# Moving the second half of a bias table's load, addition, mask and copies to a later place

**Profile.** The page is one execution under the profiler, slowest core; times in us unless marked ns, Lnnn a source line. Parts: engine busy times, 40 slices in busy tenths (PEclk is TensorE's granted clock), DMA queues, the critical chain, the costliest instruction groups (busy, mean ns, idle before and its releaser), DMA issues.

```text
span 486.9 us, 8478 instructions; the slowest of 8 cores (480.0 to 486.9 us)
## 1 busy us (share of the span) xinstructions
PE 430.0 (88%) x3082; PEld 186.4 (38%) x3082; DVE 331.1 (68%) x595; ACT 264.6 (54%) x386; POOL 137.7 (28%) x222
## 2 busy tenths in 40 slices
PE   6686867588999899999999969999999999989992
PEld 5354523323444544544444434334333323322131
DVE  3897899977888855743665286778778676676132
ACT  4653243377778685464255335412222787879971
POOL 4377630002434430200410431564343213030011
PEclk9786759779999999999999978999999999999997
DMA  7766469420503000000000541767152100000000
GB/s 204 258 195 192 137 149 321 167 68 11 123 5 66 4 3 1 1 3 0 0 1 0 159 101 53 204 196 159 31 176 81 64 4 1 2 3 1 2 22 22
DMA packets 30512, 38.81 MB, mean 80 GB/s; under 512 B 3516, under 2 KB 24896, under 8 KB 29568
## 3 DMA queue, kind: packets, MB, share of 16 engines
q1 hardware_dynamic: 29416, 37.76, 27.8%
q10 hardware_dynamic: 1056, 0.52, 0.4%
HBM read 27.98 MB, written 10.09 MB: 78 GB/s over the span
## 4 chain that ended last, share of the span: by engine, by line
PE 43%; issue 6%; ACT 5%; DVE 5%; POOL 4%; DMA 3%; SPq 0%; POOLq 0%; DVEq 0%; ACTq 0%
PE PS L622 7%; PE PS L817 5%; PE PS L742 4%; PE PS L596 4%; PE PS L754 4%; PE PS L806 4%; PE PS L807 3%; PE PS L569 3%; ACT probs L937 3%; DVE nmax L1122 2%; PE PS L553 2%; PE PS L709 1%; PE PS L548 1%; PE PS L775 1%; PE PS L743 1%
## 5 line engine op out<-in xcount | busy, mean ns | idle before, releaser
L1122 DVE TENSOR_REDUCE nmax<-PS 128x2 f32<-128x1024 f32 (+3 forms) x152 | 171.9, 1163 | 30.0 <-PE PS L583 14.1
L937 ACT ACTIVATE probs<-PS 128x1024 f32<-128x1024 f32 (+1 forms) x160 | 143.2, 939 | 56.0 <-DVE PS L1139 38.8
L569 PE MATMUL PS<-kst,qst 48*128 48x512 bf16 (+3 forms) x384 | 63.2, 350 | 19.6 <-ACT probs L937 7.5
L596 PE MATMUL PS<-qst,kst 50*128 50x512 bf16 (+3 forms) x384 | 55.1, 337 | 8.5 <-ACT probs L937 4.0
L622 PE MATMUL PS<-probs,vb 128*9 128x512 f32 (+3 forms) x512 | 55.2, 514 | 2.7 <-ACT probs L937 1.5
L1434 POOL TENSOR_SCALAR_AFFINE_SELECT probs<-probs 128x256 f32<-128x256 f32 x64 | 25.3, 409 | 83.4 <-ACT probs L937 82.5
L1139 DVE TENSOR_TENSOR PS<-PS,biasT 128x512 f32<-128x512 f32 x64 | 36.6, 623 | 12.7 <-PE PS L596 12.6
L1323 POOL TENSOR_TENSOR st<-st,const 128x4 f32<-128x4 f32 x34 | 23.9, 712 | 75.5 <-ACT zb L950 49.0
L569 PEld LDWEIGHTS PS<-kst,qst 48*128 48x128 bf16 x384 | 19.7, 97 | 59.6 <-issue 19.2
L596 PEld LDWEIGHTS PS<-qst,kst 50*128 50x128 bf16 x384 | 15.2, 94 | 60.5 <-issue 21.6
L1451 POOL TENSOR_TENSOR t<-t,biasT 128x512 f32<-128x512 f32 x22 | 27.9, 1272 | 35.3 <-DVE t L1300 25.8
(11 more groups left out here) (255 smaller groups left out, 600.5 us busy)
## 6 DMA issues: line engine op xcount, KB each, us to landing
biasT<-scratch_weights SPq DMA_DIRECT2D x64, 128.0 KB, 3.6
qst<-scratch_parts SPq DMA_DIRECT2D x24, 192.0 KB, 3.5
kst<-scratch_parts SPq DMA_DIRECT2D x24, 192.0 KB, 4.6
biasT<-in_rel_t SPq DMA_DIRECT2D x2, 1024.0 KB, 10.0
scratch_parts<-q SPq DMA_DIRECT2D x5, 384.0 KB, 4.2
scratch_parts<-k SPq DMA_DIRECT2D x5, 384.0 KB, 3.6
scratch_parts<-q SPq DMA_DIRECT2D x5, 256.0 KB, 4.2
scratch_parts<-k SPq DMA_DIRECT2D x5, 256.0 KB, 2.3
```

The costliest lines, as they stand in the source:

```text
L569: mm = nc.tensor.matmul(PS[:, place + i, c - keys:c], stack_of(m.qst, i)[:, s, hl // 2, qt * 128:(qt + 1) * 128], stack_of(m.kst, i)[:, s, ...
L596: mm = nc.tensor.matmul(PS[:, ring + i, c:c + T - q0], stack_of(m.kst, i, ROWS + MAX_PARTS)[:, u % 2, hl // 2, kt * 128:(kt + 1) * 128], s ...
L937: act.activation(probs[:, n % 4, :, 0:w], PS[:, r:r + 2, 0:w], ACT.Exp, scale=1.0 if a == 0 else RSQ8).then_inc(free, 2)
L1122: dve.tensor_reduce(m.nmax[:, s, qt].rearrange("p (n i) -> p i n", i=2) [:, :, heads[0] // 2:heads[-1] // 2 + 1], PS[:, place:place + 2, 0 ...
```

**Old kernel.**

| | before |
|---|---|
| time, median of 3 runs | 490.01 us (489.61 to 491.4) |
| profiled execution, its own time | 488.93 us |
| span of its slowest core (of all: 480.0 to 486.9) | 486.9 us |
| TensorE matmul busy | 430.0 us (88%) |
| VectorE busy | 331.1 us (68%) |
| ScalarE busy | 264.6 us (54%) |
| GpSimd busy | 137.7 us (28%) |
| mean granted TensorE clock of that core | 0.935 |

**Computes.**

```python
x = L0_attn_x                                   # (16, 512, 128)
xn = _layernorm(x)
x = x + _L0_attn_ref(xn, ...) + _L0_ffn_ref(xn, ...)
xn = _layernorm(x)
x = x + _L1_attn_ref(xn, ...) + _L1_ffn_ref(xn, ...)

def _L0_attn_ref(x, Wq, Wk, Wv, Wo, rel, ln_gamma, ln_beta):
    x0, xn = x, _layernorm(x, ln_gamma, ln_beta)
    q = proj(Wq) / math.sqrt(DH)                # 16 heads of 8
    k = proj(Wk)
    v = proj(Wv)
    scores = jnp.einsum('bhid,bhjd->bhij', q, k)
    dist = jnp.clip(i[:, None] - i[None, :], 0, 128)
    scores = scores + rel[:, dist][None]
    scores = jnp.where(causal[None, None], scores, -jnp.inf)
    attn = softmax(scores)
    return x0 + (attn @ v) @ Wo.T
```

**Patch.** The load of the table's second half moves from the opening loads to behind batch 0's first stack load. Its addition (VectorE) and mask (GpSimd) move from batch 1's `xn` to batch 1's `k1`, and its bf16 copies (VectorE and ScalarE) from batch 1's `q1` to batch 1's `v1`. The first half stays as it was, and unit 3, where the second half is first read, comes after all of these.

```diff
-BIAS_AT = {item: n for n, item in enumerate(i for i in ORDER if i[0] == "xn")}
-COPIED_AT = {("v0", 0): 0, ("q1", 1): 1}
+BIAS_AT = {("xn", 0): 0, ("k1", 1): 1}
+COPIED_AT = {("v0", 0): 0, ("v1", 1): 1}
 ...
             sp.dma_start(sinT, rope_sin).then_inc(sem["rope_in"], 16)
-            load_bias(1)
 ...
                     load_stack(b, 0, 1)
+                    if b == 0:
+                        load_bias(1)
 ...
                 if item in COPIED_AT:
                     copy_bias(nc.vector, COPIED_AT[item]).then_inc(sem["bias_max"], 1)
+                if item in BIAS_AT and kind != "xn":
+                    above_far(BIAS_AT[item])
 ...
                     normalise(m, m.xn, m.xt, m.S[0], e["xn"])
-                    above_far(BIAS_AT[item])
+                    if item in BIAS_AT:
+                        above_far(BIAS_AT[item])
 ...
-                elif item in BIAS_AT:
+                elif item in BIAS_AT and kind == "xn":
                     causal_bias(BIAS_AT[item])
 ...
                 elif kind in ("q1", "k1"):
+                    if item in BIAS_AT:
+                        causal_bias(BIAS_AT[item])
                     freed(pool, item)
```

**Forecast.** The prediction took VectorE to set the opening's pace, with gains bounded by batch 1's first stack; 1.64 + 1.41 - 0.65 = 2.4 us, taken as 2.0 on 490.0, gave 492.0 us, range 488.7 to 494.3.

**Outcome.** New time over old: 1.0068, so slower.

The changed kernel takes 494.14 us (median of 4 runs) beside 489.85 us for the kernel before; the ratio is 1.0068, 95% interval 1.004 to 1.0095, which is about 3.3 us slower (0.0068 x 489.85; by the interval 2.0 to 4.7 us). One of the changed kernel's four runs (503.37 us) was slow, with a lower clock on one die, and is left out of the ratio; the difference of the two medians, 4.3 us, lies inside the interval. The profiled execution took 494.27 us, and its slowest core spans 492.2 us.

A forecast was written before the change was run, and what follows sets the result against it.

The forecast's parts named there:

- the sum: Whole kernel: addition 1.64 us plus copies 1.41 us, less 0.65 us back in the opening, gives 2.4 us of loss.
- The work taken out early buys next to nothing: Opening, 22 to 37 us: removing VectorE's 2.28 us addition and 1.4 us of copies mostly turns into waiting for batch 1's first stack.
- Up to 0.65 us comes back: Batch 1's query and key parts: VectorE could start at 28.6 instead of 29.25 us, unless the table's queued megabyte eats the gain.
- The addition costs 1.64 us: At about 56.7 us, behind the wait: the 2.28 us addition returns, 0.64 us of idle absorbs part, 1.64 us remain.
- GpSimd's mask delays the second stack of batch 1: GpSimd masks behind the late addition before rotating batch 1's keys; second stack some 2.5 us later, but it has slack.
- The copies cost 1.41 us: At about 85 us: the moved copies fall in a nearly full VectorE and cost 1.41 us there.
- Some of it is absorbed in TensorE's waits: Last step of the forecast: TensorE's own waits absorb part of the 2.4 us, so 2.0 us on 490.0 is taken.
- within 0.5%: Whole kernel: time changes by no more than 0.5%, chance 0.50; slower by over 0.5% had 0.38, faster 0.12.

**Why the prediction was right, and where it missed.**

The main cause is this: VectorE's addition and copies stood ahead of a wait for batch 1's first stack, where they cost nothing, and were moved behind it, where they cost. Both halves were measured. With the early addition shrunk to one column of 256, the kernel took the same time (ratio 1.0004, 0.9986 to 1.0021). With the addition and its mask alone moved to their new place it was 2.3 us slower (1.0046, 1.0029 to 1.0063), and with the copies alone at their new place also 2.3 us (1.0047, 1.003 to 1.0064); the same copies put just ahead of the wait cost nothing (0.9982, 0.9957 to 1.0006). The whole change cost 3.3 us (1.0068, 1.004 to 1.0095). Two kernels that should have won the addition's cost back did not do so in the time: the changed kernel with the addition put back ahead of the wait (1.0064, 1.0041 to 1.0088) and with the late addition shrunk to one column (1.0054, 1.0026 to 1.0082). In their traces VectorE was 1.8 and 1.7 us less late than with the whole change at 168 us, and most of that went to a lower TensorE clock around 180 us (last section).

The time, 494.14 us, lies only 0.16 us inside the upper end of the range, 494.3. Three terms of the sum were too favourable, all in the same direction, so it is in part luck that the range held.

*The work taken out early buys next to nothing, since all wait for batch 1's first stack.* Right. TensorE's wait for that stack grew from 2.42 to 4.60 us on the slowest cores, and VectorE's ahead of its first row maximum from 1.27 to 3.42 us.

*Up to 0.65 us comes back, as batch 1's parts start sooner, unless the table's megabyte eats it.* The sum counted it as a gain, and it was a loss. The parts did not start sooner: VectorE waited 2.72 us for ScalarE ahead of them and began them at 29.17 us on the slowest core, against 29.25 on that of before. The stack was not earlier but later: in the three kernels with the load behind the first stack, batch 1's stack load was issued at 38.1 to 38.4 us, in the six with the load in the opening at 36.5 to 37.3 us. The stores that this stack load waits for (384 KB ones) took 4.6 to 5.9 us from issue to landing on four cores of the changed kernel, and 3.0 to 3.3 us on the same cores before. The Trainium skill, DMA: Bandwidth & Descriptors, section "Issuing engines are not separate DMA queues", says that DMAs initiated by ScalarE, SyncE or GpSimd run on the same 16 DMA engines and interleave; the longer landings agree with that, though no run shows which packets stood in whose way. By the row maximum ahead of the moved addition, at 55 us, VectorE was 0.8 us late. In the time no cost of the load was seen: with the load back in the opening, and all else as changed, the kernel took 494.96 us (ratio 1.008, 1.0064 to 1.0097). In the trace VectorE was then 4.1 us late at 168 us, against 4.7 us with the whole change.

*The addition costs 1.64 us, after 0.64 us of idle time has absorbed the rest.* The mechanism was right and the size too small: the stretch of VectorE around it grew from 11.97 to 14.28 us, by 2.3 us (medians over the cores). On core 0 the addition itself, less the idle time, made 1.5 us of that, near the forecast. The missing 0.7 us came by a path that the prediction had seen and called harmless. It said that GpSimd's mask delays the second stack of batch 1, which has slack. But GpSimd waits for the late addition before it masks, and ScalarE, in its order, makes the parts of the keys that GpSimd rotates behind the mask before the first exponentials. So the exponentials and the matmuls behind them came 2.8 us later on core 0, counted from the row maximum ahead of the addition, and VectorE waited 1.67 us for these matmuls, where it had not waited; 1.1 us of that is offset, as two short VectorE instructions ahead of the wait took 0.4 us in place of 1.4. With the addition done early and the mask left late, the wait was gone and the stretch took 11.78 us. The addition's own length was no surprise: 2.28 us in both places; the Trainium skill, VectorE: DVE Perf Modes, section "The TRN2 errata — SBUF-src ops pay a fixed extra latency per instruction", gives (N+151)/0.96 ns for such an addition in float32, which is 2.29 us for 2,048 columns, and the trace agrees.

*The copies cost 1.41 us in a nearly full VectorE.* Right in the trace: the stretch of VectorE around them grew from 1.46 to 2.87 us in every kernel that has them there. In the time, moved alone, they cost 2.3 us; on six of its eight cores 1.4 us was lost to TensorE's clock around 180 us, which the kernel before did not lose in its profiled execution.

*Some of it is absorbed in TensorE's waits, so 2.0 us of the 2.4.* This step missed: on the median core of the trace nothing was absorbed. The start's 0.8 us, the addition's 2.3 and the copies' 1.4 make 4.5 us, and VectorE was 4.7 us late at 168 us and still at 282 us. The runs put the whole at 3.3 us, with an interval of 2.0 to 4.7. The 2.0 us made "within 0.5%" the likeliest case; the ratio lies at 0.68%. The two pieces moved alone would add up to about 4.5 us by their times, each with an interval of more than 0.8 us to either side; in the trace they add without overlap (2.6 and 1.6 us late at 168 us alone, 4.1 us together).

**What to carry to other kernels.**

Before work is moved out of a busy stretch, look for the wait that ends the stretch: instructions ahead of it can be free although their engine is full, and the same instructions behind it are paid. Then follow each engine's order from the new place: a short step on a slack engine (here GpSimd's mask, 1.1 us, waiting for the late addition) can hold up another engine's next urgent work, since in this kernel every engine does its steps in a fixed order. The cheap test is to shrink the work at either place and to move one piece at a time, and to compare the same instruction over all cores ahead of and behind the change.

**What the runs showed of the hardware that was not expected.**

TensorE's clock fell for a few microseconds in some profiled executions and not in others. Between two VectorE instructions at 174 and 186 us, all eight cores of the kernel before, of the changed one and of the changed one with the load back took 12.4 us. With the copies moved alone six of eight took 13.9 us, with the late addition shrunk five, with the addition ahead of the wait four, and one or two in the three others. Busy time by stretch with the copies moved alone (core 0); the last three columns are TensorE's granted clock, the DMA share and GB/s:

```profile
170.00:178.00 8.00, 7.02 (x86) 3.47 (x79) 6.26 (x12) 6.24 (x12) 3.95 (x7) 1.00 0.01 2
178.00:182.00 4.00, 4.00 (x24) 0.92 (x22) 0.76 (x3) 2.72 (x4) 2.06 (x6) 0.57 0.01 4
```

and in the kernel before:

```profile
170.00:178.00 8.00, 7.17 (x75) 3.54 (x70) 4.62 (x11) 7.29 (x11) 3.42 (x9) 1.00 0.01 2
178.00:182.00 4.00, 4.00 (x34) 1.55 (x34) 2.16 (x4) 2.35 (x4) 0.53 (x2) 1.00 0.02 4
```

For most of these four microseconds the clock was granted at its lower level, 1.2 GHz, while TensorE was busy throughout; ahead of it TensorE had been busy 7.02 of 8 us, against 7.17 in the kernel before. The cost is 1.4 us on a core, as much as the effects looked for here. In the profiled executions it took back most of the gain of two experiments: 1.8 and 1.7 us ahead of the changed kernel at 168 us, 0.6 and 0.5 us ahead at 187 us. As each kernel was profiled once, it is open whether the clock fell because of the small changes upstream or by chance; why it fell was not found.

Two short VectorE instructions (a cast and a subtraction on 128x32 values) took 0.2 us each, or up to 1.2 us. In the profiles of before and after, every one of the 59 that took over 0.3 us ended within 0.06 us of the end of a GpSimd instruction. That VectorE was held by GpSimd is the likely reading; no run tested it.
